# Output bias added by GpSimd in fp32 instead of by TensorE, and the FFN weights split one step later

## What was changed

`bout` now lies in fp32 on all 128 partitions (`bout_rows`). A new GpSimd function, `add_bout(t)`, adds it to the tile of h that is kept for the residual, once ACT has read that tile for the second layer norm. It runs 64 times, four times in a step. DVE's `output(0)` waits until all four additions of its group are made. `ffn_out` loses the product with ones; the tiles `ones` and `bout_parts`, two GpSimd fills, two ACT copies and one DVE subtraction in the setup go. `ffn_weights` on ACT and DVE moves from the end of step -1 into step 0. The order of work is written anew in the lists of all five engines: below those parts of it that the prediction uses.

```diff
-        bout_parts = sb("bout_parts", [M, D], F16)
-        ones = sb("ones", [M, P], F16)
+        bout_rows = sb("bout_rows", [P, D], F32)
...
-            sp.dma_start(bout_f, bout.rearrange("(a d) -> a d", a=1).broadcast_to([M, D])).then_inc(bout_loaded, 16)
+            sp.dma_start(bout_rows[:, :], bout.rearrange("(a d) -> a d", a=1).broadcast_to([P, D])).then_inc(bout_loaded, 16)
...
+            def add_bout(step, t):
+                g = tile_group(step, t)
+                n = T * g.n + t
+                if step.first(0) and t == 0:
+                    pool.wait_ge(bout_loaded, 16)
+                pool.wait_ge(h_norm, n + 1)
+                h = xr[:, g.slot, t, :]
+                pool.tensor_tensor(h, h, bout_rows[:, :], ALU.add).then_inc(bout_added, 1)
...
             def output(step, t):
                 h = xr[:, step.group(-2).slot, t, :]
+                if t == 0:
+                    dve.wait_ge(bout_added, T * step.group(-2).n + T)
...
-                pe.matmul(mm.bank(step, "out", t), ones[:, :], bout_parts[:, :], start=True, stop=False)
                 for part in range(2):
                     last = pe.matmul(mm.bank(step, "out", t), gT[:, part, P * t:P * (t + 1)], wout[:, :],
-                                     start=False, stop=(part == 1))
+                                     start=(part == 0), stop=(part == 1))
...
-            def ffn_weights():
+            def ffn_weights(step):
+                if not step.first(0):
+                    return
```

More of the change, by code:

```diff
@@ L544, in fill_step @@
                 ahead, soft, late = (AHEAD in step.parts, SOFT in step.parts, LATE in step.parts)
+                if soft:
+                    place_rest(step)
+                    turn_p(step, 0)
+                    turn_p(step, 1)
+                    turn_p(step, 2)
+                    turn_p(step, 3)
                 if late:
                     place_values(step)
[L547 to L554, removed]
                 if ahead:
@@ L557, in fill_step @@
                     turn_x(step, 1)
+                if soft:
+                    place_wout(step)
+                    next_values(step)
+                if ahead:
                     turn_x(step, 2)
@@ L1040, in loop_step @@
                     relus(step, 5)
-                    relus(step, 6)
                 if back:
@@ L1044, in loop_step @@
                 if ffn:
+                    relus(step, 6)
                     relus(step, 7)
@@ L1055, in loop_step @@
                     p_part(step, -1)
+                if front:
+                    q_part(step, 0)
                 if soft:
@@ L1082, in loop_step @@
                     a_part(step, 0, 1)
+                if front:
+                    q_part(step, 2)
                 if back:
@@ L1130, in drain_step @@
                     exps(step, 0)
+                if back:
+                    p_part(step, -2)
+                if soft:
                     exps(step, 1)
@@ L1157, in drain_step @@
                     a_part(step, 0, 1)
+                if front:
+                    q_part(step, 1)
+                    q_part(step, 2)
                 if back:
@@ L1426, in loop_step @@
                     a_low(step, 1, 1)
+                if front:
+                    q_low(step, 0)
                 if soft:
@@ L1519, in drain_step @@
                     output(step, 2)
+                if front:
+                    q_low(step, 3)
+                if ffn:
                     output(step, 3)
@@ L1710, in fill_step @@
                 if soft:
-                    logits(step, 0)
+                    logits(step, 1)
+                    logits(step, 2)
                 if late:
@@ L1729, in fill_step @@
                     pv(step, 0, 1)
-                    logits(step, 6)
                     wo(step, 0)
@@ L1765, in loop_step @@
                 if soft:
-                    logits(step, 4)
                     logits(step, 5)
```

392 lines of the change are left out of this document (187 added, 205 removed).

## What the kernel has to compute

```python
x = x + xattn(layernorm(x), ctx, ctx, mask, Wq, Wk, Wv, Wo)   # x (4, 2048, 512), 16 heads of 32, 77 keys
y = layernorm(x)
s = y @ Win + bin_                                  # (rows, 64)
h = relu(s[..., None] * W1 + b1)                    # (rows, 64, 16)
g = einsum('btmh,mh->btm', h, W2) + b2              # (rows, 64)
x = x + (g @ Wout + bout)                           # bout: 512 numbers, the same for every row
```

## Where the time went without the edit

| | us |
|---|---|
| median of 3 runs | 942.89 (941.86 to 945.23) |
| the profiled execution's own time | 940.78 |
| its span, first to last instruction | 939.1 |
| mean granted TensorE clock over the span | 0.905 of 2.4 GHz |

### One profiled run, no edit

How to read it: one execution, slowest core, us unless ns; L and a number is a source line. 1 busy time by engine, 2 the same in 40 slices (tenths; PEclk the granted TensorE clock), 3 DMA queues, 4 the chain that set the end, 5 groups by cost and what they waited for, 6 DMA issues and landing times.

```text
span 939.1 us, 16984 instructions
## 1 busy us (share of the span) xinstructions
PE 796.4 (85%) x5778; PEld 377.8 (40%) x5778; DVE 664.4 (71%) x1199; ACT 535.2 (57%) x835; POOL 530.8 (57%) x500
## 2 busy tenths in 40 slices
PE   6865788989979796989989896979899798988666
PEld 5433344443535252434435352444435353534121
DVE  1337687787868686786878785887868687878322
ACT  3354547565665746665665656575666658565512
POOL 6034576756574756656575755666575657565510
PEclk9977889998989897999989897999989898999876
DMA  9413473747766575747576565837476566353711
GB/s 335 114 45 80 100 145 74 152 119 162 147 119 149 124 175 97 166 95 175 123 140 148 122 165 102 163 96 163 123 146 144 123 163 121 72 132 77 140 45 68
DMA packets 329111, 120.90 MB, mean 129 GB/s; under 512 B 316783, under 2 KB 317447, under 8 KB 329019
## 3 DMA queue, kind: packets, MB, share of 16 engines
q1 hardware_dynamic: 328443, 119.09, 57.3%
q10 hardware_dynamic: 576, 0.64, 0.2%
HBM read 22.64 MB, written 16.78 MB: 42 GB/s over the span
## 4 chain that ended last, share of the span: by engine, by line
PE 72%; DVE 10%; ACT 5%; issue 5%; POOL 3%; DMA 3%; SPq 0%; ACTq 0%; POOLq 0%; DVEq 0%
PE tr_banks L1582 17%; PE mm_banks L1582 17%; PE lg_banks L1619 9%; PE mm_banks L1637 7%; PE mm_banks L1683 5%; PE mm_banks L1694 4%; PE lg_banks L1616 3%; ACT inner L955 3%; PE tr_banks L1674 3%; PE mm_banks L1692 2%; DVE qT L1262 2%; PE mm_banks L1574 1%; POOL p_parts L719 1%; DVE probs L1277 1%; DVE row_max L1273 1%
## 5 line engine op out<-in xcount | busy, mean ns | idle before, releaser
L719 POOL TENSOR_TENSOR p_parts<-probs,p_parts 128x616 f16<-128x616 f32 x128 | 172.0, 1355 | 70.0 <-ACT p_parts L935 69.8
L1582 PE MATMUL tr_banks<-xT,wqT 128*128 128x512 f16 x768 | 179.7, 386 | 6.6 <-DMA xT<-x_parts 5.4
L713 POOL TENSOR_TENSOR probs<-probs,row_inv 128x616 f32<-128x616 f32 x128 | 154.3, 1217 | 48.1 <-DVE row_inv L1293 48.1
L1582 PE MATMUL mm_banks<-woT,aT 128*128 128x512 f16 x768 | 171.0, 379 | 1.3 <-DVE aT L1299 0.6
L1619 PE MATMUL lg_banks<-k_blocks,qT 128*128 128x308 f16 x768 | 152.4, 316 | 0.0
L1273 DVE TENSOR_REDUCE row_max<-lg_banks 128x8 f32<-128x616 f32 x128 | 100.8, 787 | 65.6 <-PE lg_banks L1619 65.2
L935 ACT ACTIVATE p_parts<-probs 128x616 f16<-128x616 f32 x128 | 90.5, 712 | 62.8 <-POOL probs L713 56.8
L1277 DVE TENSOR_TENSOR probs<-lg_banks,row_max 128x616 f32<-128x616 f32 x128 | 102.4, 800 | 29.7 <-POOL p_parts L719 19.1
L927 ACT ACTIVATE probs<-probs 128x616 f32<-128x616 f32 x128 | 90.9, 713 | 51.3 <-DVE probs L1277 50.1
L1674 PE MATMUL tr_banks<-s_parts,spread 128*128 128x512 f16 x128 | 58.7, 479 | 70.0 <-ACT inner L955 35.2
L1582 PEld LDWEIGHTS tr_banks<-xT,wqT 128*128 128x128 f16 x768 | 73.7, 99 | 107.4 <-issue 26.3
(11 more groups left out here) (96 smaller groups left out, 995.7 us busy)
## 6 DMA issues: line engine op xcount, KB each, us to landing
xr<-in_x SPq DMA_DIRECT2D x32, 512.0 KB, 4.6
out_x<-xr SPq DMA_DIRECT2D x32, 512.0 KB, 3.1
v_now<-v_blocks SPq DMA_DIRECT2D x6, 384.0 KB, 2.9
pT<-p_parts SPq DMA_TRANSPOSE x128, 3.6
k_blocks<-kT_all SPq DMA_DIRECT2D x32, 38.5 KB, 2.5
pT<-in_L_xattn_Wk SPq DMA_DIRECT2D x1, 1024.0 KB, 8.9
wq_raw<-in_L_xattn_Wq SPq DMA_DIRECT2D x1, 1024.0 KB, 12.9
qT<-in_L_xattn_Wv SPq DMA_DIRECT2D x1, 1024.0 KB, 15.1
```

The lines of the kernel that those rows point to most:

```text
L713: pool.tensor_tensor(block_of(k), block_of(k), inv, ALU.mult).then_inc(probs_ready, 1)
L719: pool.tensor_tensor(p_parts[:, k % PS, 1, 0:2 * LW], probs[:, k % 4, :], p_parts[:, k % PS, 0, 0:2 * LW], ALU.subtract).then_inc(p_lowere ...
L1582: last = pe.matmul(bank, stationary(a, c), moving(b, c), start=(n == 0), stop=(n == len(passes) - 1))
```

## Forecast, written ahead of the run

A long stretch of TensorE work plus a latency chain over four engines sets the step. Loop -14.6, fill -2.5 and drain -2.3 sum to -19.4 us, taking the median from 942.89 to 923.5 us, range 904 to 942.

## Measured

Change in run time: -3.0%.

The changed kernel takes 914.9 us (median of four runs, 913.8 to 916.9) where the kernel before took 944.1 beside it (941.9 to 945.7): a ratio of 0.970, interval 0.967 to 0.973. The forecast was 923.5 with a range of 904 to 942. The largest term of the forecast was right; much of the rest came about otherwise than forecast.

What follows compares the result with a forecast made beforehand.

Steps and rivals of the forecast that it cites:

- The products with ones: In the output products, dropping those with ones saves TensorE 1.42 us a step, with bounds 0.90 and 1.42.
- wo2: One logits block is left to cover ACT's copy and DVE's subtraction: new TensorE wait, +0.3 us a step (0 to 1.2).
- VectorE's tail: DVE's sums2 and residual0, now behind maxima6, must fit before wo1 ends: +0.4 us a step (0 to 1.2).
- The FFN head: relu0 to relu3 run without an exp and copy between them, but g(0) waits for relu3: -0.5 us a step.
- Loop: -1.22 us a step over the 12 loop steps with an FFN part, -14.6 us.
- Fill: With a better SP queue, q0 of step 1 begins at 117.9, not 120.39: -2.5 us (-6 to +3).
- Drain: DVE's last outputs come earlier without ones, -1.9 us over four; with the list moves together -2.3 us (0 to -6).
- GpSimd holds VectorE up: Rival: four more GpSimd instructions a step, through shared ports, make sums1 and hence wo2 late; 938 us, chance 0.17.
- The clock comes back too late: Rival: g(0) waits, so the clock stays low through logits1 and q0, +3.8 us a step; 954 us, chance 0.12.
- Everything is passed on (902): Rival: wo2 and DVE's tail cost nothing, half of the steps keep the full clock; 902 us, chance 0.14.
- The signs that were named: Right: g(0) distance near 50.2, logits2 0.90 after out0, wo2 waits 0.3. Wrong: clock 0.5 in q0, DVE awaiting additions.
- the side that had 0.82: Kernel gets faster: the forecast, the 902 us rival and two thirds of the 938 us rival, chance 0.82.

Runs made afterwards that it cites:

- The bias alone: Kernel before the change, all its lists kept, with only the bias moved from TensorE's products to GpSimd's additions: 923.2 us against 941.4, ratio 0.980.
- the orders alone: Changed kernel with all new lists and the late split, but the bias left on TensorE as products with ones: 933.0 us, ratio 0.990.
- the old loop lists: Changed kernel with the five loop lists of before, bias additions kept, fill and drain as changed: 914.7 us, ratio 0.971.
- the old fill lists: Changed kernel with the fill lists of before, FFN weights split one step earlier again: 919.2 us, ratio 0.975.
- the kernel without the additions: Changed kernel without GpSimd's 64 additions of bout and the first output's wait for them: 913.5 us, ratio 0.971.
- The last experiment: VectorE's two subtractions for wo2 put ahead of the second tile's sums, in the kernel with old middle and early next-step logits (890.8 us): 925.1 us.

## Looking back

### Why the forecast was right, and where not

**The products with ones (forecast 1.42 a step): right, and mis-sized.** The bias alone measures 1.70 in the two stretches that hold the outputs. The step that was off is the one that began to count at the first product with ones, "six products, take 1.61", and took 0.90 for the four that stay. The four take 0.86, and the last product before the ones is longer too: q0 to its successor was 644.32 - 641.62 = 2.70 and is 626.71 - 624.11 = 2.60. That makes 1.61 + 0.10 - 0.86 = 0.85 for a pair. The weight loads show where it goes:

```profile
643.58 0.31 PEld L1582 LDWEIGHTS tr_banks<-xT,wqT 128*128 128x128 f16 x2
644.31 0.09 PEld L1692 LDWEIGHTS mm_banks<-bout_parts,ones 64*128 64x128 f16 x1 [0.42 <-issue]
644.63 0.11 PEld L1694 LDWEIGHTS mm_banks<-wout,gT 128*128 128x128 f16 x2 [0.23 <-issue]
```

In q0 a load starts together with the product ahead of its own: that of the product at 644.01 starts at 643.79, as the product before it does. The load of the 64 rows at 644.31 and the one behind it at 644.63 start only with their own products (644.32 and 644.64), about 0.1 later each. So the forecast's reading, that the weights with 64 rows are not loaded under the product before, holds; it left out that they delay the loads on both sides, so that the product ahead is longer too. The page TensorE: Matmul & The Clock Gate of the Trainium skill, whose section Back-to-back issue gap would have given 0.52 by the estimate in the forecast, is farther off than the row; by it the loop's term would have been -0.32 a step, a quarter of the forecast's -1.22 and not the half that the forecast says.

**wo2 (+0.3): right** in place and size, 0.31 to 0.32 in each of the twelve steps; but it is not the price of the bias. It stands in every step of the kernel with the orders alone and in none of that with the bias alone.

**VectorE's tail (+0.4): wrong.** `ffn_in` to pre0 went from 5.06 to 4.98. The 0.65 of idle time before residual1 sufficed; in the step shown some of it is left:

```profile
657.47 0.69 DVE L1312 SCALAR_TENSOR_TENSOR xr<-mm_banks,xr 128x512 f32<-128x512 f32 x1 [0.30 <-PE mm_banks L1598]
```

**The FFN head (-0.5): too small, and the middle was forgotten.** It gains 1.03, and not through the place of the first logits, since the kernel with these moved back keeps it (12.12): the waits behind the relus shrink, as these follow each other without a gap. What failed is the list of what is behind it: the forecast counted wo2 and did not see that out2, moved up by one block of logits, needs the bank that VectorE still has to read from out0. With it and the split pair the new orders lose 1.06 again, and the old loop lists do as well as the new ones. The three terms together were forecast as +0.2 a step and measure +0.08: nearly right as a sum, by luck: the errors cancel.

**Loop: -14.6 forecast, -19.1 measured.** The bias, net of what comes back behind it, is 52.08 - 50.41 = 1.67 a step by the kernel with the old loop lists, so 12 x 0.25 = 3.0 of the 4.5 us is the ones; the other 1.4 is the three terms above, 12 x 0.12. The split is rough: by the bias alone it is 52.08 - 50.57 = 1.51, and by the orders alone 51.83 - 50.49 = 1.34.

**Fill: -2.5 forecast;** -1.1 in this pair of traces, -4.3 by runs. The checkpoint fails: q0 of step 1 starts at 119.78, not at 118. SP's queue in front of it, and its wait there:

```profile
112.55 1.24 SPq L455 DMA_TRANSPOSE xT<-x_parts  x1
115.46 1.23 SPq L463 DMA_TRANSPOSE hT<-h_space  x1
116.73 1.31 SPq L455 DMA_TRANSPOSE xT<-x_parts  x1
```

```profile
SPq L463 <- POOL h_space L697: 1.6, 1, 1.6
```

```profile
119.78 4.44 PE L1598 MATMUL tr_banks<-xT,wqT 128*128 128x512 f16 x12 [2.91 <-DMA xT<-x_parts]
```

The step that failed is the one that let the queue run on behind `place_wout`. turn_x3, which q0 needs, stands behind turn_h0, and turn_h0 waits for GpSimd's `h_low0`. That came only 0.61 earlier than before (115.46 for 116.07), and so did q0. Without these 1.6 us q0 would have come at about 118.2 (an estimate). The same wait stood there before (2.4 us), and in the kernel with the old fill lists it is 3.1 and q0 starts at 122.80.

**Drain: -2.3 forecast, -6.65 measured.** The forecast priced the outputs without ones (the bias alone gives 160.65 - 159.73 = 0.9) and gave the drain's new lists a gain of 0.4 three times and a loss of 0.4 twice. That is the term that was mis-sized: the lists bring 5.1 by the traces and 4.7 by the runs, with 31 instead of 43 us at 1.2 GHz. By which of their moves stays open.

**The rivals.** *GpSimd holds VectorE up:* no. The duration of the tiny scaling (min, median, max in ns), to be read against the earlier trace rows:

```profile
L1295 DVE TENSOR_SCALAR row_sum<-row_sum x64: 174/557/1315, 79.2 to 855.7; 128x16 f32<-128x16 f32 x64
```

Its median doubled from 265 to 557 ns, which taken alone would speak for the rival. But in the kernel without the additions it is 919 ns and the time is the same, and the 64 together take 38.9 us after (mean 608) as against 38.4 before. The rule of the Trainium skill that the forecast weighed (SBUF — State Buffer, Who interferes with whom) agrees with the spread of 174 to 1,315 ns: all 50 scalings of over 0.3 us start while a GpSimd instruction runs and end just behind it. How often it strikes is not set by the number of GpSimd's instructions, as this pair shows. The last experiment shows what the rival would have cost, had it struck in the wrong place: sums held up by some 2.6 us made the step 2.2 longer at the next pv. *The clock comes back too late:* no, q0 runs at its old pace (2.76 for 12 products, as in the earlier trace rows), and logits0 behind `g` too. *Everything is passed on (902):* in part; in some steps the low stretch got shorter, 75 us at 1.2 GHz in the loop for 92 before, and the time lies between this rival and the forecast.

**The signs that were named.** Right: from one `g(0)` to the next it takes 665.20 - 616.29 = 48.91 in the step shown, and the ten ordinary steps of the loop have a mean of 49.8, near the 50.2; logits2 follows out0 by 0.86; the waits behind `s_parts` are 34.8/16 = 2.2 each; wo2 waits, though the profile does not name aT as its releaser. Not seen: waits at `g` behind inner in the loop. One reading of the forecast was off without harm: the low clock of the earlier trace rows, in the microsecond from 682, lies not in TensorE's pause but behind its end at 680.51. None of the signs against it came: `pv` waits for transposed probabilities in the fill and the drain only.

**The chances** came out on the side that had 0.82, but the sum of 923.5 owes its nearness to errors that cancel within the loop.

### What to carry to other kernels

When a list is re-ordered, follow each moved instruction to the bank, buffer or chain that it needs next, and look for the stretch that gets longer: here a head shorter by 1.03 us and a middle longer by 1.06 showed no sign in the step's time, only in the stretches between landmarks. A pause of the engine that sets the pace should be filled with work of the next step, even where the step's own dependencies make the pause unavoidable; that took another 15 us off. And try the parts of a change alone: the half that moved work between engines carried two thirds of the gain, the hand-written lists of the loop nothing.

### What the runs showed of the hardware that was not expected

Ninety-six products whose results are thrown away made the kernel faster by 5.7 us, because they stood in a pause: the loop's granted clock rose from 0.94 to 0.97. GpSimd's fp32 addition of 128x512 in place took 1.269 us, against 1.158 for the subtraction of the same shape with an fp16 result.
